# Four gathers of GpSimd fetched row by row on SyncE, addresses read into a register

## The edit

In tiles 5, 8, 11 and 14 the gather of feature column 12, half 1, is left out of GpSimd's program. Its 128 rows are fetched by SyncE instead, one row a DMA, with the row number loaded from `idx_row` in SBUF into a register of SyncE. They land in a `lent` buffer of the tile's own, and the other half of that column is gathered there too. SyncE issues 40 such rows after the four DMAs of each tile, from tile 0 on, so that its 512 rows are spread over tiles 0 to 12. TensorE waits for the tile's rows before the fourth block of transposes.

```diff
+    LENT = (5, 8, 11, 14)
+    SLOT_ROWS = 40
+    LENT_C, LENT_H = FH - 1, 1
+
+    def landed(t, k):
+        return sum(16 * (2 * len(BLOCKS[k]) - (k == len(BLOCKS) - 1 and v in LENT)) for v in range(t % BUF, t + 1, BUF))
...
+        lent = [sb(f"lent{i}", [P, 2, E]) for i in range(len(LENT))]
...
+        lent_loaded = [sem(f"lent_loaded{i}") for i in range(len(LENT))]
...
+            def lend(n):
+                i, p = divmod(n, P)
+                row = sp.value_load(idx_row[p:p + 1, LENT[i], LENT_H, LENT_C:LENT_C + 1], min_val=0, max_val=F * V - 1)
+                sp.dma_start(lent[i][p:p + 1, LENT_H, :], table_rows[bass.ds(row, 1), :]).then_inc(lent_loaded[i], 16)
+
+            sp.wait_ge(rows_ready, 2)
             for t in range(TILES):
                 s = t % BUF
...
                 for l in range(L):
                     sp.dma_start(pairs[s][l * F:(l + 1) * F, :, :],
                                  diag[s][0:F, l * Q:(l + 1) * Q, :]).then_inc(relaid[s], 16)
+                for n in range(t * SLOT_ROWS, min((t + 1) * SLOT_ROWS, len(LENT) * P)):
+                    lend(n)
...
                     for c in chunks:
                         for h in range(2):
+                            if t in LENT and (c, h) == (LENT_C, LENT_H):
+                                continue
+                            dst = lent[LENT.index(t)][:, h, :] if t in LENT and c == LENT_C else emb[s][:, c, h, :]
                             nc.gpsimd.indirect_dma_start(
-                                emb[s][:, c, h, :], None, table_rows,
+                                dst, None, table_rows,
                                 bass.IndirectOffsetOnAxis(ap=idx_row[:, t, h, c:c + 1], axis=0)
                             ).then_inc(gathered[s][k], 16)
...
-                    pe.wait_ge(gathered[s][k], (use + 1) * len(chunks) * 2 * 16)
+                    pe.wait_ge(gathered[s][k], landed(t, k))
+                    if t in LENT and LENT_C in chunks:
+                        pe.wait_ge(lent_loaded[LENT.index(t)], P * 16)
...
                     for i, c in enumerate(chunks):
+                        src = lent[LENT.index(t)] if t in LENT and c == LENT_C else emb[s][:, c, :, :]
                         last = nc.tensor.transpose(turned[k % 2][:, i * P:(i + 1) * P],
-                                                   emb[s][:, c, :, :].rearrange("p h e -> p (h e)"), ident[:, :])
+                                                   src[:, :, :].rearrange("p h e -> p (h e)"), ident[:, :])
```

## The computation

```python
emb = tables[jnp.arange(N_FEAT)[None, :], inputs]          # 2048 x 26 x 64
flat = emb.reshape(B, N_FEAT * EMBED)
lz = flat @ lin_w + lin_b                                  # 256 outputs
delta = jnp.einsum('bfe,of->boe', emb, inner_w)
lp = jnp.sqrt(jnp.sum(delta * delta, axis=-1))             # 256 outputs
prod_out = jnp.concatenate([lz, lp], axis=1)
h = jax.nn.relu(prod_out @ w1 + b1)
return jax.nn.sigmoid(h @ w2 + b2)
```

## Baseline

| | before |
|---|---|
| time, median of 3 runs | 552.67 us (552.6 to 552.82) |
| profiled execution's own time | 552.48 us |
| its span in the trace | 550.7 us |
| GpSimd busy, share of the span | 393.9 us, 72% |
| TensorE matmuls busy, share of the span | 418.7 us, 76% |
| VectorE, ScalarE busy | 135.1 us, 134.2 us |
| mean granted clock of TensorE | 0.721 of full speed |

### Its profile

How to read it: one execution, slowest core, us unless ns; L and a number is a source line. 1 busy time by engine, 2 the same in 40 slices (tenths; PEclk the granted TensorE clock), 3 DMA queues, 4 the chain that set the end, 5 groups by cost and what they waited for, 6 DMA issues and landing times.

```text
span 550.7 us, 8733 instructions
## 1 busy us (share of the span) xinstructions
PE 418.7 (76%) x3654; PEld 386.7 (70%) x3654; DVE 135.1 (25%) x373; ACT 134.2 (24%) x324; POOL 393.9 (72%) x424
## 2 busy tenths in 40 slices
PE   0089996889797888796786959868696875949587
PEld 0059895879696777795685849768595865849576
DVE  1240132313130414141211314021131411213131
ACT  0020142314130505141302213031231412113141
POOL 6777777777777777777777777777777777777700
PEclk9999999655857677968565665757656595676758
DMA  2532222222222222222232222213222121222201
GB/s 25 99 90 27 26 41 41 55 27 29 54 34 48 28 55 27 55 33 50 27 55 27 55 26 27 55 27 55 26 55 27 26 55 27 55 27 48 34 5 29
DMA packets 23065, 22.20 MB, mean 40 GB/s; under 512 B 13042, under 2 KB 14706, under 8 KB 23026
## 3 DMA queue, kind: packets, MB, share of 16 engines
q0 software_dynamic: 13312, 13.66, 19.0%
q1 hardware_dynamic: 9570, 7.98, 5.3%
q10 hardware_dynamic: 144, 0.01, 0.0%
HBM read 15.64 MB, written 0.01 MB: 28 GB/s over the span
## 4 chain that ended last, share of the span: by engine, by line
POOL 71%; issue 23%; PE 3%; DMA 1%; SPq 0%; DVE 0%; POOLq 0%; ACT 0%; DVEq 0%
POOL emb L200 71%; PE gram L273 2%; PE sums L290 1%; DMA emb<-in_L_rec_tables_dram,idx_row 0%; DMA idx_raw<-in_r_inputs_dram 0%; DMA pairs<-diag 0%; SPq L175 0%; POOLq L62 0%; DVE diag L313 0%; PE head L296 0%; PE turned L254 0%; DVE square L419 0%; ACT lp L350 0%; PE sums L301 0%; DVE hid L425 0%
## 5 line engine op out<-in xcount | busy, mean ns | idle before, releaser
L200 POOL DMA_INDIRECT emb<-in_L_rec_tables_dram,idx_row x416 | 392.9, 945 | 128.7 <-issue 126.5
L273 PE MATMUL gram<-xt 64*128 64x104 f32 x1024 | 156.4, 419 | 12.3 <-ACT xt L307 6.5
L273 PEld LDWEIGHTS gram<-xt 64*128 64x128 f32 x1024 | 151.7, 312 | 17.3 <-ACT xt L307 8.2
L313 DVE COPY diag<-gram 26x104 f32<-26x104 f32 x256 | 85.4, 334 | 99.5 <-PE gram L273 96.9
L313 ACT COPY diag<-gram 26x104 f32<-26x104 f32 x256 | 85.5, 334 | 90.6 <-PE gram L273 88.3
L281 PE MATMUL head<-xt,fold 64*32 64x64 f32 x1664 | 94.6, 284 | 0.0
L281 PEld LDWEIGHTS head<-xt,fold 64*32 64x32 f32 x1664 | 90.3, 136 | 2.9 <-issue 2.9
L290 PE MATMUL sums<-pairs,ww 104*128 104x128 f32 x448 | 70.9, 332 | 19.4 <-DMA pairs<-diag 19.4
L290 PEld LDWEIGHTS sums<-pairs,ww 104*128 104x128 f32 x448 | 67.8, 243 | 23.7 <-DMA pairs<-diag 23.7
L254 PE MATMUL turned<-ident,emb 128*128 128x128 f32 x208 | 47.6, 383 | 44.4 <-DMA emb<-in_L_rec_tables_dram,idx_row 40.6
L254 PEld LDWEIGHTS turned<-ident,emb 128*128 128x128 f32 x208 | 33.7, 192 | 54.3 <-DMA emb<-in_L_rec_tables_dram,idx_row 47.5
(11 more groups left out here) (35 smaller groups left out, 55.8 us busy)
## 6 DMA issues: line engine op xcount, KB each, us to landing
emb<-in_L_rec_tables_dram,idx_row POOLq DMA_INDIRECT x416, 2.7
pairs<-diag SPq DMA_DIRECT2D x64, 91.0 KB
lin_sb<-in_L_rec_lin_w_dram SPq DMA_DIRECT2D x1, 1664.0 KB
idx_raw<-in_r_inputs_dram SPq DMA_DIRECT2D x31, 6.5 KB, 2.2
w_sb<-in_L_rec_w_dram SPq DMA_DIRECT2D x1, 64.0 KB
inner_sb<-in_L_rec_inner_w_dram SPq DMA_DIRECT2D x1, 26.0 KB, 2.4
idx_raw<-in_r_inputs_dram ACTq DMA_DIRECT2D x1, 6.5 KB, 2.5
lin_b_sb<-in_L_rec_lin_b_dram SPq DMA_DIRECT2D x1, 1.0 KB
```

What stands on the lines that cost most here:

```text
L200: nc.gpsimd.indirect_dma_start(emb[s][:, c, h, :], None, table_rows, bass.IndirectOffsetOnAxis(ap=idx_row[:, t, h, c:c + 1], axis=0)).then ...
L273: last = nc.tensor.matmul(gram[n % GRAMS][:, g * K:(g + 1) * K], xt[s][rows, b0:b0 + QUAD, :].rearrange("p b f -> p (b f)"), xt[s][rows, b ...
L313: last = copy(diag[s][0:F, 0:F, first + j:first + STEP_B:QUAD].rearrange("p f g -> p g f"), gram[n % GRAMS][j * SLOTS:j * SLOTS + F, 0:GRO ...
```

## On the chip

New time over old: 1.533, so slower.

The kernel takes 847.38 us (845.05 to 849.56, 4 runs) against 552.63 us in the same comparison: 1.533 times as long, 95% interval 1.529 to 1.538. The profiled execution has a span of 843.2 us, 292.5 us more than the 550.7 us of before.

What follows compares the result with a forecast made beforehand. The prediction took GpSimd's gathers to bound the kernel: four fewer at 1.25 us save 5.0 us, SyncE's added rows just fit off the chain, so 552.7 - 5.0 = 547.7 us, range 546.5 to 610 us.

Steps and rivals of the forecast that it cites:

- GpSimd bounds the kernel, and four gathers are worth 5.0 us: GpSimd's gathers: one comes every 1.25 us, all on the chain, so taking four away saves 5.0 us.
- TensorE can take up 1.25 us in a tile: TensorE, next after GpSimd: its 3.7 us of waits in a tile exceed the 1.25 us it must take up.
- 40 rows fit if one costs under 0.73 us: SyncE's queue per tile: 32.5 us less 3.1 us for four DMAs, over 40 rows, allows 0.73 us a row.
- A row costs about 0.65 us: SyncE's price per row: issue 0.32 to 0.65 us plus guessed load and arithmetic; 0.4 to 1.0 us, likely near 0.65.
- The other side: Rival on SyncE: 0.9 us a row, late DMAs, TensorE then GpSimd wait, about 633 us; slower by over 0.2%: 0.38.
- The rows are issued more than a tile ahead of their use: SyncE's rows for tiles 5, 8, 11, 14: issued by tiles 3, 6, 9, 12, over a tile before use.

## Afterwards

### Why the prediction was wrong

**The main cause.** A row fetched by SyncE costs 1.24 us of its queue, 1.27 us in the mean of 40, not 0.65 us. Forty of them and the four `pairs` DMAs make a slot of 54.2 us where SyncE had about 30 us, so SyncE comes to the `pairs` DMAs of the next tile, which TensorE's sums wait for, some 25 us after their data is ready. TensorE stands before the sums (333.3 us in all, 19.4 us before), GpSimd behind TensorE (264.7 us), and 13 such slots make the kernel 847.4 us instead of 552.6 us. Two runs show it from both sides. With all 512 row DMAs kept but their addresses constants of the program, a row costs 0.29 us and the kernel takes 547.43 us. With the rows unchanged at 1.23 us each, but 20 a tile in place of 40, it takes 549.86 us. Only where the product of price and number passes what SyncE has is time lost.

**GpSimd bounds the kernel, and four gathers are worth 5.0 us: right.** It was read from 945 ns busy and 0.30 us of gap for each gather. With four gathers taken away and the row addresses constant the saving showed in full (552.41 to 547.43 us), with two gathers taken away half of it (2.55 us).

**TensorE can take up 1.25 us in a tile: right.** It was read from its 3.7 us of waits for gathers in one tile. Otherwise the run with constant addresses and the one with 20 rows a tile would have shown less than 1.25 us for each gather.

**40 rows fit if one costs under 0.73 us: the right question, its bound a little wide.** It used GpSimd's pace of 32.5 us a tile. The kernel before keeps that pace only from tile 6 on ((472.97 - 245.70) / 7 = 32.5 us); from tile 0 to tile 6 the `pairs` DMAs go out every 27.8 us ((245.70 - 79.11) / 6), as TensorE starts late and catches up. The mean of the 13 is 30.3 us, which leaves (30.3 - 3.1) / 40 = 0.68 us for a row. With 20 rows a tile a slot was 29.4 us: the kernel was 12 us behind at tile 6, level at tile 12, and lost nothing.

**A row costs about 0.65 us: the step that failed.** The sum was 0.32 to 0.65 us for the issue and a guess of 0.1 to 0.7 us for load and arithmetic. These bounds add up to 0.42 to 1.35 us, which holds the measured 1.24 us; the prediction wrote 0.4 to 1.0 us, and took 0.65 us. The issue was a little below its bounds: 0.27 us, 0.22 us in the best order. The rest was sized too low, and in three terms:

- load and check alone are 0.57 us: the load 0.27 us, the register operations 0.15 us, the range check 0.02 us, and gaps of 0.04 to 0.05 us behind each of the three; a whole row has six instructions. In a run with the 512 loads and no row DMAs this was still hidden, at 552.38 us.
- with loads and row DMAs in turn, a load takes 0.49 us and a DMA 0.27 us. Eight loads and then eight DMAs bring them to 0.27 and 0.22 us, and the kernel from 847.38 to 718.79 us. In the change's order this is 0.26 us a row.
- the address arithmetic of the DMA has two more instructions of 37 and 29 ns and their gaps, some 0.15 us.

The issue was priced from DMAs in the trace of the kernel before; load, check and arithmetic, 0.97 us of the 1.24 us, rested on a guess. Even at the top of that guess with the measured issue, 0.7 + 0.27 = 0.97 us, the row would be under its real price. The Trainium skill, on the page "Runtime: NRT & Kernel Launch", section "Instruction fetch mechanics", gives about 200 ns a register for loads from HBM, because a load is a round trip. That is for another memory; here the register came from SBUF, and the traces have 269 ns behind another load and 488 ns in the change's order. With that page's figure for the load a row comes to 1.24 - 0.49 + 0.20 = 0.95 us, an estimate, and is again too cheap.

**The other side: the right mechanism at too small a price.** The prediction had late `pairs` DMAs holding TensorE and then GpSimd, with 0.9 us a row, 6.6 us a slot and 633 us. With the measured price a full slot is 54.2 - 30.3 = 23.9 us more. The thirteen slots, the last with 32 rows, took 695.9 us in place of 393.9 us, 302.0 us more, less a tail that is 9.4 us shorter, and the spans differ by 292.5 us. The range ended at 610 us, so it did not even hold its own rival at 633 us, nor the top of its own price: 1.0 us a row gives slots of 43.1 us, 10.6 us too long, and 547.7 + 13 x 10.6 = 685 us.

**The rows are issued more than a tile ahead of their use: no longer so once they don't fit, and it hid a second limit.** In the changed kernel itself TensorE never waited for them, but only since it was late as well: the last row for tile 14 went out at 774.5 us and was used at 790.6 us, 16 us later. With the `pairs` DMAs moved to ScalarE, out of the rows' way, the kernel still took 739.12 us: 512 rows then took 656.4 us of SyncE, and TensorE waited 76.8 us for those of tile 14. So the order in SyncE's program is not the whole loss: of the 295 us, 108 us came back by freeing the order, and the other 187 us are what SyncE lacks for 512 rows at this price.

**The transfers themselves cost nothing visible.** In the run with constant addresses TensorE's waits for the `pairs` DMAs summed to 19.6 us and those for the gathers to 40.4 us, as before the change (19.4 and 40.6 us), though 512 small transfers shared SyncE's queue, and GpSimd's gather stayed at 945 ns. The Trainium skill, on the page "DMA: Bandwidth & Descriptors", section "SWDGE vs HWDGE vs iDMA", says that DMAs of GpSimd and of SyncE come in on different queues inside each DMA engine, which takes turns between them. The unchanged waits for the gathers agree with that, though no run here looked inside a DMA engine.

### What to carry to other kernels

An engine that looks idle in the busy shares may be the one that everything waits for. Before work is put on its queue, find what stands behind that work in program order, how long the engine waits for it, and compare that with the number of items times the full price of one, load, check, address arithmetic, issue and gaps; beyond that time each microsecond was paid in full here (9.8 us less in each of 13 slots gave 129 us), below it 256 items were free. Compare the prices of both sides too: one row cost SyncE 1.24 us, as much as one whole gather of 128 rows cost GpSimd (1.25 us), so four gathers became 512 items of the same price. Where the price has a term that no trace at hand shows, such as a register load here, the forecast is two cases and not one, and the range has to hold both. The work that comes every tile should be timed at the pace the tiles really have, which need not be that of the bounding engine from the first tile on.

### What the runs showed of the hardware that was not expected

- The same two instructions cost SyncE more in turn than in groups: register loads from SBUF 488 ns and row DMAs 265 ns in turn, 271 and 220 ns in groups of eight. It is the change from one kind to the other that costs: within the groups of eight a load right behind a row DMA still took 527 ns (median of 51) and a row DMA right behind a load 265 ns. Loads with no row DMAs at all were at 269 ns. Why it is so, no trace here shows.
- A DMA of one row of 256 bytes at a constant address costs SyncE 0.29 us (244 ns and a gap), less than half of the 0.65 us of a DMA of 64 x 26 indices; 512 of them left no mark on the other transfers.
- The load right behind the `pairs` DMAs (91 KB each) takes longer still: 0.77 to 1.21 us in the 13 slots of the run with loads in eights, and of the run with loads alone.
